# Local attention: scores and block masks as 64x64 tiles of TensorE

## The edit

The scores of a chunk, 128 keys by 96 queries for each head, become two products of 64 keys each, placed in the two column halves of PE; with the two heads in the two row halves, four quarters are used. The mask of the maxima, one product with a full identity for each head and group, becomes two products of 64x64, with a second copy of the mask whose halves are swapped. The maxima are turned with a stationary of 128 columns in place of 32 (the result still lies in partitions 96 to 127).

```diff
-        block_mask = own("block_mask", [128, 7, KB], BF16)
+        half_mask = [own(f"half_mask{m}", [128, 7, KB], BF16) for m in range(2)]
...
-        max_parts = [own(f"max_parts{g}", [128, 32], BF16) for g in range(2)]
+        max_parts = [own(f"max_parts{g}", [128, 128], BF16) for g in range(2)]
...
@@ maximum
-                    for h in range(2):
-                        nc.tensor.matmul(banks[h][:, 0:KB * n], ident_b[:, :], block_mask[:, g:g + n, :], start=True, stop=True)
+                    if not isinstance(l, int):
+                        pe.sem_inc(passed, 1)
+                    for u in range(2):
+                        for h in range(2):
+                            rows = slice(64 * h, 64 * h + 64)
+                            nc.tensor.matmul(banks[h][64 * u:64 * u + 64, 0:KB * n], ident_b[rows, rows], half_mask[int(u != h)][rows, g:g + n, :],
+                                             start=True, stop=True, tile_position=(64 * h, 64 * u), skip_group_check=True)
@@ scores
-                        for h in range(2):
-                            last = nc.tensor.matmul(PS[:, 4 + h, QC * i:QC * i + QC], kT[par][64 * h:64 * h + 64, QC * c:QC * c + 128],
-                                                    qT[par][64 * h:64 * h + 64, QC * c:QC * c + QC], start=False, stop=True,
-                                                    tile_position=(64 * h, 0), skip_group_check=True)
+                        for w in range(2):
+                            for h in range(2):
+                                key = QC * c + 64 * w
+                                last = nc.tensor.matmul(PS[64 * w:64 * w + 64, 4 + h, QC * i:QC * i + QC], kT[par][64 * h:64 * h + 64, key:key + 64],
+                                                        qT[par][64 * h:64 * h + 64, QC * c:QC * c + QC], start=False, stop=True,
+                                                        tile_position=(64 * h, 64 * w), skip_group_check=True)
@@ max_rows
-                        last = nc.tensor.matmul(PS[96:128, 4, QC * g:QC * g + QC].rearrange("p (u n) -> p u n", u=2), max_parts[g][:, :],
-                                                ident_b[:, :].rearrange("p (u n) -> p u n", u=2)[:, :, 0:48], start=True, stop=True,
-                                                tile_position=(0, 96))
+                        last = nc.tensor.matmul(PS[:, 4, QC * g:QC * g + QC].rearrange("p (u n) -> p u n", u=2), max_parts[g][:, :],
+                                                ident_b[:, :].rearrange("p (u n) -> p u n", u=2)[:, :, 0:48], start=True, stop=True)
@@ maxima (VectorE)
-                    found = max_parts[g][:, 0:12].rearrange("p (h c) -> p h c", h=2)[:, :, 0:n]
+                    found = max_parts[g][:, 96:108].rearrange("p (h c) -> p h c", h=2)[:, :, 0:n]
```

More of the change, by code:

```diff
@@ L1173, in window_layers @@
         floors = own("floors", [128, 2])
-        st_E, st_mask = (V[m][:, :, :].rearrange("p c n -> p (c n)")[:, 0:n] for m, n in ((0, 14 * 128), (1, 7 * KB)))
+        st_E, st_masks = (V[m][:, :, :].rearrange("p c n -> p (c n)")[:, 0:n] for m, n in ((0, 14 * 128), (1, 2 * 7 * KB)))
+        st_own, st_other = st_masks[:, 0:7 * KB], st_masks[:, 7 * KB:2 * 7 * KB]
         normed_tok = gated[0][:, :].rearrange("p (t c) -> p t c", t=BT)
@@ L1359, in _ @@
                 sp.dma_start(st_E, I["c_E"]).then_inc(loaded, 16)
-                sp.dma_start(st_mask, I["c_blocks"]).then_inc(loaded, 16)
+                sp.dma_start(st_own, I["c_blocks"]).then_inc(loaded, 16)
+                for u in range(2):
+                    sp.dma_start(st_other[64 * u:64 * u + 64, :], I["c_blocks"][64 - 64 * u:128 - 64 * u, :]).then_inc(loaded, 16)
                 sp.wait_ge(wqk_split, 2)
@@ L1422, in second_batch @@
                     pe.wait_ge(zeroed, ZEROED)
-                    pe.wait_ge(consts_made, 4)
+                    pe.wait_ge(consts_made, 5)
                 def values(r, s, pair):
@@ L1480, in keep_warm @@
                     for _ in range(n):
-                        nc.tensor.matmul(PS[:, 4, 0:480], ident_b[:, :], block_mask[:, 0:6, :], start=True, stop=True)
+                        nc.tensor.matmul(PS[:, 4, 0:480], ident_b[:, :], half_mask[0][:, 0:6, :], start=True, stop=True)
                 def late(l, b, p, slot):
@@ L1654, in late @@
                             if isinstance(l, int) and l == 0 and (b, p, f) == (0, 0, 0):
-                                act.wait_ge(consts_made, 4)
+                                act.wait_ge(consts_made, 5)
                             n = min(2, CHUNKS - 2 * f)
@@ L1808, in _ @@
                     nc.gpsimd.tensor_copy(R[0:QC, g, :], ident_b[0:QC, 0:QC]).then_inc(consts_made, 1)
-                pool.wait_ge(loaded, 32)
+                pool.wait_ge(loaded, 64)
                 nc.gpsimd.tensor_copy(E[:, :, :].rearrange("p e n -> p (e n)"), st_E).then_inc(consts_made, 1)
-                nc.gpsimd.tensor_copy(block_mask[:, :, :].rearrange("p c n -> p (c n)"), st_mask).then_inc(consts_made, 1)
+                for mask, staged_mask in zip(half_mask, (st_own, st_other)):
+                    nc.gpsimd.tensor_copy(mask[:, :, :].rearrange("p c n -> p (c n)"), staged_mask).then_inc(consts_made, 1)
                 pool.wait_ge(bases_in, 32)
```

## What the kernel has to compute

```python
def local_attention(q, k, v):          # window w = 32
    bq = q.reshape(b, h, nw, w, d)
    bk2, bv2 = look(k), look(v)        # each window and the one before it
    mask = (it < jb) | (it > jb + w) | (jb == -1)
    sim = jnp.einsum('bhwie,bhwje->bhwij', bq, bk2) * QK_SCALE
    sim = jnp.where(mask, -jnp.finfo(sim.dtype).max, sim)
    attn = jax.nn.softmax(sim, -1)
    out = jnp.einsum('bhwij,bhwje->bhwie', attn, bv2)

def attn_layer(x, Wqkv, qs, ksc, Wo):
    ...                                # q and k: l2norm, scale, rotary
    return local_attention(q, k, v) ... @ Wo

for i in range(DEPTH):                 # DEPTH = 6
    x = attn_layer(shift_tokens(x), ...) + x
    x = ffn_layer(shift_tokens(x), ...) + x
```

## Where the time went without the edit

| | before |
|---|---|
| time, median of 3 runs | 5864.9 us (5859.68 to 5867.44) |
| profiled execution | 5870.52 us, span 5868.5 us |
| mean granted TensorE clock | 0.957 of full speed |
| scores, L1408, matmul records | 8448, mean 283 ns from start to end |
| maxima, L1389, matmul records | 8448, median 198 ns from start to end |
| masks of the maxima, L1384, matmul records | 768, median 362 ns from start to end |

### Its profile

The page is one execution under the profiler, slowest core; times in us unless marked ns, Lnnn a source line. Parts: engine busy times, 40 slices in busy tenths (PEclk is TensorE's granted clock), DMA queues, the critical chain, the costliest instruction groups (busy, mean ns, idle before and its releaser), DMA issues. The chain is left out here.

```text
span 5868.5 us, 157891 instructions
## 1 busy us (share of the span) xinstructions
PE 5444.8 (93%) x59490; PEld 3916.8 (67%) x59490; DVE 4284.4 (73%) x6500; ACT 4035.5 (69%) x7192; POOL 2737.1 (47%) x2483
## 2 busy tenths in 40 slices
PE   8997986899999999999998899899999999999998
PEld 3334442677777777777776333677777777777776
DVE  7876654777777777777775886777777777777775
ACT  5783654677777776777775677677777776777775
POOL 1101100566556666556663110666555656556663
PEclk8996998899999999999999899899999999999999
DMA  0000000100000000000000000100000000000000
GB/s 13 2 2 5 2 3 8 36 17 16 20 14 19 17 16 21 16 17 16 17 20 10 5 2 2 36 17 16 20 14 20 15 16 22 15 17 17 17 19 18
DMA packets 128852, 87.40 MB, mean 15 GB/s; under 512 B 33332, under 2 KB 121936, under 8 KB 128056
## 3 DMA queue, kind: packets, MB, share of 16 engines
q1 hardware_dynamic: 128056, 76.74, 4.6%
HBM read 68.96 MB, written 1.05 MB: 12 GB/s over the span
## 5 line engine op out<-in xcount | busy, mean ns | idle before, releaser
L1737 POOL TENSOR_TENSOR cross<-raw,tab_b 128x512 f32<-128x512 f32 x768 | 997.7, 1324 | 364.4 <-ACT raw L1603 361.6
L737 DVE TENSOR_REDUCE arena<-PS 128x1 f32<-128x512 f32 (+3 forms) x1408 | 828.6, 647 | 217.3 <-PE PS L550 134.2
L1743 POOL CAST kT_b<-kT 128x512 bf16<-128x512 f32 x384 | 253.2, 659 | 1250.1 <-ACT kT L1659 1250.1
L688 ACT ACTIVATE arena<-PS 128x1024 f32<-128x1024 f32 (+1 forms) x704 | 669.0, 968 | 200.1 <-PE PS L573 124.7
L1828 DVE TENSOR_TENSOR rot<-PS,tab_a 128x512 f32<-128x512 f32 x768 | 523.6, 687 | 350.9 <-PE PS L1453 194.1
L1603 ACT COPY raw<-PS 128x512 f32<-128x512 f32 x768 | 447.3, 591 | 352.4 <-PE PS L1453 306.0
L1857 DVE TENSOR_TENSOR oT<-PS,rec_den 128x384 f32<-128x384 f32 (+1 forms) x576 | 299.4, 520 | 457.0 <-ACT rec_den L1637 455.0
L1844 DVE TENSOR_TENSOR rot<-rot,cross 128x1024 f32<-128x1024 f32 x384 | 608.5, 1585 | 15.2 <-POOL cross L1737 15.2
L1408 PE MATMUL PS<-qT,kT 64*128 64x96 f32 x8448 | 613.9, 283 | 0.0
L1851 DVE TENSOR_TENSOR rot<-rot,inv_norm 128x1024 f32<-128x1024 f32 x384 | 583.2, 1519 | 14.2 <-ACT inv_norm L1619 3.7
L1629 ACT ACTIVATE PT<-PS 128x768 f32<-128x768 f32 (+1 forms) x576 | 438.7, 762 | 175.5 <-PE PS L1408 170.7
(11 more groups left out here) (260 smaller groups left out, 13012.4 us busy)
## 6 DMA issues: line engine op xcount, KB each, us to landing
w_qk<-in_w_pairs SPq DMA_DIRECT2D x196, 128.0 KB, 2.1
w_v<-in_w_pairs SPq DMA_DIRECT2D x100, 128.0 KB, 2.2
w_o<-in_w_out_pairs SPq DMA_DIRECT2D x192, 64.0 KB, 1.9
xs<-staged SPq DMA_DIRECT2D x24, 224.0 KB, 2.6
w<-in_L_ffn_W SPq DMA_DIRECT2D x12, 341.0 KB
q_parts<-max_rows SPq DMA_DIRECT2D x192, 2.0 KB
V<-in_c_E SPq DMA_DIRECT2D x2, 896.0 KB, 7.7
w<-in_L_ffn_W SPq DMA_DIRECT2D x24, 64.0 KB
```

The source lines that it names most:

```text
L688: nc.scalar.activation(PT[u % 6].rearrange("p (a n) -> p a n", a=2)[:, :, first_q:512], PS[:, 2 * (u % 2):2 * (u % 2) + 2, first_q:512], A ...
L737: nc.vector.tensor_reduce(maxima[:, 2 * m + h, qt, kh:kh + 1], bank[:, 0:keys_of(qt, kh)], AX.X, ALU.max).then_inc(bank_free, 1)
L1737: nc.gpsimd.tensor_tensor(dst[:, :, :, o:o + 32], src[:, :, :, other:other + 32], tab[:, :, o:o + 32].unsqueeze(2).broadcast_to([128, 8, 2 ...
```

## Measured

New time over old: 0.9723, so faster.

| | before | after |
|---|---|---|
| time, median | 5865.4 us of 4 runs (5859.68 to 5867.44) | 5703.5 us of 4 runs (5692.63 to 5707.54) |
| ratio, 95% interval | 1 | 0.9723 (0.9706 to 0.9739) |
| span of the profiled execution | 5868.5 us | 5690.6 us |
| mean granted TensorE clock | 0.957 | 0.958 |

The kernel became 162 us faster (5865.4 less 5703.5). The profiled execution of after is the fastest of its four runs and that of before (5870.5 us) lies above all of its four, so the two spans are 178 us apart. The clock did not move (0.957 and 0.958).

The account below looks back on a forecast made before the run. TensorE was taken to bound the local layers; scores 1.0 and masks 0.48 us an item, together 1.5 over 192 items, make 280 us, 70% through, 195 us: 5670 us, range 5585 to 5800.

Parts of the forecast that it names:

- TensorE bounds the local layers: Local layers: TensorE, busy 93% of the span, sets the time, at about 22 us an item, falling to 20.5.
- The term of the scores: Products of the scores: four overlapping quarters cost 0.18 us a chunk, saving 0.09 for 11 chunks, 1.0 us an item.
- The rival in the prediction: Scores: float32 stationary loads go one after another, 0.37 us a chunk, 0.10 more; 5984 us, chance of slower 0.09.
- The term of the masks: Masks ahead of the maxima: four quarter products cost about one, 0.22 us; with the wider group 0.48 us an item saved.
- turning the maxima moves almost nothing: Turn of the row maxima: the wider stationary was claimed to change almost nothing in time.
- The share that comes through: Whole kernel: 70% of the 280 us saved on TensorE was expected to shorten the time, 195 us.
- waits for exponentials and rotations: TensorE nearer to VectorE's chain: waits hidden so far were to appear, leaving 70% of the saving.

## Review

### Why the prediction was right, and where it was off

The main cause of the gain is that the scores now keep four quarters of TensorE at work at once. The scores alone, put into the kernel before, made it 98 us faster, of 162 for the whole change. With masks and turn as in the change, but the same 64x64 products of the scores ordered so that only two quarters work at a time, the kernel took 5864.4 us, and with the old 64x128 products 5800.9: small tiles without four quarters at work lose. Masks and turn together, without the scores, made the kernel 59 us faster. (An item is one pair of heads in one layer and batch, 192 in all; a chunk is 96 queries with 128 keys, and a step is one of its three batches of 4, 4 and 3 chunks; the turn is the pair of products that turns the row maxima of the scores.)

- That TensorE bounds the local layers held: its busy time fell by 254.8 us and the time by 162, while the other engines' work stayed. Its work was put at about 22 us an item; the trace of before has 23.4 (2243.9 us in the first 96 items), which changes nothing in the sum.
- The term of the scores was forecast at 1.0 us an item (0.09 a chunk, 0.18 in place of 0.27) and measured 0.69: a step of four chunks took 0.82 us, 0.21 a chunk. This is the term that was mis-sized: it gave a third less. The estimate took the rate of the products with V for quarters that each do the same work. For each further chunk that came out: with three chunks a step of scores takes 0.65 us and with four 0.82, so a chunk more costs 0.17, and the products with V take 0.55 and 0.71, so 0.16. But about 0.14 us of a step of scores does not depend on the chunks, against 0.07 for V. A step so takes 0.10 us more than the products with V on as many chunks, 0.3 us an item, which is the whole miss; what the 0.14 us is was not tested.
- The rival in the prediction, that the loads of float32 stationaries go one after the other at 46 ns a record, fell: four quarters ran at 26 ns a record. The Trainium skill says in "TensorEngine Tiling (Array Packing)", under Key Properties, that different tiles can load and multiply in parallel; the trace agrees, with 26 ns a record in four quarters and 38 in two.
- The term of the masks, 0.48 us an item, measured 0.55 at the masks themselves in one item (0.54 by the medians over all items), but 0.17 of it was lost again behind the two groups of maxima, 0.10 and 0.07 by the medians, which the prediction left out. The semaphore increment that the change puts into TensorE's queue accounts for about 0.01 of the 0.10, though alone it made the kernel before 12 us slower; the cause of the rest stays open.
- That turning the maxima moves almost nothing missed: 0.19 us became 0.07 in the item shown, and with the old turn put back the changed kernel took 5716.2 us, 13 more than 5703.5. The old turn used a strip of 32 columns between two groups of full products. The loads suggest the same for the masks. In the kernel before, the masks were full products and the maxima tiles, and the loads of the maxima began 0.45 us after the first of the masks, near the end of their records:

```profile
2204.98 0.11 PEld L1384 LDWEIGHTS PS<-block_mask,ident_b 128*128 128x128 bf16 x2 [0.44 <-issue]
...
2205.43 0.24 PEld L1389 LDWEIGHTS PS<-kT_b,qT_b 64*48 64x48 bf16 x20 [0.33 <-issue]
```

  With both in quarters they begin 0.03 us after, under the masks' own products:

```profile
2162.70 0.11 PEld L1391 LDWEIGHTS PS<-half_mask,ident_b 64*64 64x64 bf16 x4 [0.44 <-issue]
...
2162.73 0.39 PEld L1397 LDWEIGHTS PS<-kT_b,qT_b 64*48 64x48 bf16 x20
```

  The Trainium skill states in "TensorEngine Tiling (Array Packing)", under Key Properties, that a change of tiling mode drains TensorE; the trace agrees, with 0.45 against 0.03 us. How much of the masks' gain comes from this and how much from four quarters at once, no run separates.
- The share that comes through was put at 70% of 280 us. It was 64% of 255 in the median times, 70% in the profiled executions. It differs by part: 98 of 137 us for the scores alone, 59 of 127 for masks and turn alone. What takes the rest was forecast as waits for exponentials and rotations that had been hidden. Waits for rotations were there before and grew; those for exponentials stayed small (3.9 us before, 5.8 after). In sum, the waits for the rotated q and k ahead of the transposes grew from 47.0 to 61.9 us, those for the banks ahead of the masks from 42.4 to 53.9, those ahead of the values from 4.8 to 19.8. These, all for VectorE, are 41 of 77 us of new idle time. Another 14 stand ahead of the products that bring masks and maxima into the scores' bank, where TensorE's loads waited for ScalarE's copy of the turned maxima 126 times, 11 times before; with the old turn put back this was 11 times again, and TensorE's idle time there 10.9 in place of 21.1 us. So about half of what the shorter turn saves is lost again there. For the other 22 us no single cause was shown, and no run here lightened VectorE or ScalarE to test these waits.

So the forecast of 5670 us was 34 us too low because the scores gave less than forecast: at the 70% that was expected to come through, their 1.0 us an item (190 us in all) meant 133 us, and alone they brought 98. For masks and turn it meant 64, and together they brought 59; there the turn, which had been put at nothing, made up for part of what the masks lost.

### What to carry to other kernels

Products that use half the rows of TensorE can be cut again by columns, but order neighbours so that they fall into different quarters: the same products cost 1.21 us a step in two quarters at a time and 0.82 in four. Put products of one tile shape next to each other, since a strip between full products cost 0.11 us an item here, and the loads of tiles behind full products began 0.45 us after these, in place of 0.03. And count on part of the gain only (0.46 to 0.72 of the busy time saved here), as TensorE comes earlier to what other engines have to finish first, often close behind the place where the time was saved.

### What the runs showed of the hardware

- Loading 64 in place of 128 float32 columns took 133 in place of 188 ns, and by itself did not make the scores quicker: 32 records in two quarters took 1.21 us, 16 records with full columns 1.07, the same work.
- In steps of four chunks a record took 67 ns in 64x128 tiles, 38 in two quarters of 64x64 and 26 in four, so four quarters gave 1.5 times the rate of two, not twice.
- A semaphore increment in TensorE's own queue, twice an item inside the loops, cost 12 us (ratio 1.0022, 1.0013 to 1.0031); on the timeline the median of the gap behind the first maxima moved by only 0.014 us.
